# Attention A's output one tile ahead of the transposes on TensorE, row statistics ahead of the gates on VectorE

## The diff under test

PE starts an iteration with `aout` of tile `it`, and only then transposes the normalised tile `it - 1`. The first half of `v_proj` goes ahead of `ffn_h`, and the second half ahead of `ffn_tw`. DVE takes the row statistics of tile `it` right after its addition, and `gate_top` of tile `it - 1` behind them. No instruction is added or removed, and no buffer changes.

```diff
         for it in range(TC + 3):
+            if it < TC:
+                aout(it)
             if 1 <= it <= TC:
                 if it >= 3:
                     t.wait_ge(lnC.ev, it - 2)
                 norm_tp(ffB.app, it - 1, xab, ffB.tp, pTb)
-            if it < TC:
-                aout(it)
+            if it >= 3:
+                v_proj(it - 3, 0)
             if 1 <= it <= TC:
                 if it >= 2:
                     t.wait_ge(wf.acc, it - 1)
                 ffn_h(ffB, it - 1, pH)
-            if it >= 3:
-                v_proj(it - 3, 0)
             if it == TC + 1:
                 chunk(0)
                 chunk(1)
             if 2 <= it <= TC + 1:
                 t.wait_ge(ffB.xe, min(it, TC))
                 norm_tp(lnC.app, it - 2, xnb, lnC.mm, pTb)
-            if 1 <= it <= TC:
-                ffn_tw(ffB, it - 1, pW)
             if it >= 3:
                 v_proj(it - 3, 1)
             if 1 <= it <= TC:
+                ffn_tw(ffB, it - 1, pW)
                 bias_cols(it - 1)
                 ffn_o(ffB, it - 1)
...
                 v.tensor_tensor(xv, pA[:], xv, ALU.add).then_inc(ao.ev, 1)
-            if it >= 1:
-                gate_top(ffB, it - 1, pH)
-            if it < TC:
                 v.drain()
                 row_stats(xrow(it), mvB, it, ffB.st)
             if it >= 1:
+                gate_top(ffB, it - 1, pH)
                 gate_apply(ffB, it - 1, pH)
```

## The program it belongs to

```
x = x + attn_a(layernorm(x))     # k, v summed over the rows by circular convolution, unbound with q
x = x + ffn(layernorm(x))        # logits over 8 experts, top 2, softmax; h = x A; out = (h * w) B
x = x + attn_b(layernorm(x))     # x_norm = layernorm(x)*w + b; q, k from x_norm, v from x
x = x + ffn(layernorm(x))
```

## Baseline

| what | value |
|---|---|
| time, median of 3 runs | 1053.26 us (1052.71 to 1074.49) |
| the profiled execution: its own time | 1051.9 us |
| its span on the slowest core, core 6 | 1050.2 us |
| busy over the span: PE, ACT, DVE, POOL | 86%, 65%, 38%, 32% |
| the 16 additions of attention A's output (L1264) start | from 197.6 to 380.3 us |
| of these, the first three | 197.58, 209.84, 223.14 us |
| from 197 to 258 us: PE busy, granted PE clock | 40.05 us of 61, 0.83 |
| from 258 to 319 us: PE busy, granted PE clock | 51.21 us of 61, 1.00 |
| from 258 to 319 us: POOL, DVE, ACT busy | 33.75, 33.37, 29.92 us of 61 |

### One profiled run, no edit

One profiled execution on the slowest core, in us unless ns is written; L12 is line 12 of the kernel. 1 busy time (PEld: TensorE's weight loads), 2 busy tenths in 40 slices (PEclk: granted clock), 3 DMA queues, 4 the chain that ended last, 5 costly groups with the idle time before them and its releaser, 6 DMA issues.

```text
span 1050.2 us, 19039 instructions; the slowest of 8 cores (1042.1 to 1050.2 us)
## 1 busy us (share of the span) xinstructions
PE 902.7 (86%) x6331; PEld 372.3 (35%) x6374; DVE 402.9 (38%) x763; ACT 681.1 (65%) x736; POOL 337.7 (32%) x407
## 2 busy tenths in 40 slices
PE   4589969768888878799999998998999999998884
PEld 2254544324444434333333332333333333332232
DVE  5743010155555551243333332342354444433125
ACT  4630012234545455588999887899888888889952
POOL 3334000135655551954556555443000000000000
PEclk9999979879999999999999998999999999999997
DMA  7699019003344530222221055131112121211011
GB/s 220 153 168 57 7 56 215 20 21 101 121 125 139 156 123 21 62 62 62 62 62 42 22 99 104 42 93 52 41 43 80 41 81 41 81 42 41 1 61 81
DMA packets 35411, 81.48 MB, mean 78 GB/s; under 512 B 13555, under 2 KB 14067, under 8 KB 34294
## 3 DMA queue, kind: packets, MB, share of 16 engines
q1 hardware_dynamic: 19142, 68.70, 22.2%
q0 software_dynamic: 16176, 11.57, 8.5%
HBM read 73.72 MB, written 17.57 MB: 87 GB/s over the span
## 4 chain that ended last, share of the span: by engine, by line
PE 57%; ACT 12%; issue 8%; DVE 7%; DMA 5%; POOL 5%; DVEq 4%; SPq 0%; ACTq 0%; POOLq 0%; another core or an unknown queue 0%
PE pP L631 13%; PE pP L1022 10%; ACT xt L1560 10%; PE pA L1009 5%; PE pB L1009 5%; PE pA L836 3%; PE pP L771 3%; DVEq L1171 2%; PE pB L852 2%; DMA xt<-x 2%; POOL Wb L457 2%; DVE st L1169 1%; PE pB L820 1%; PE pB L710 1%; PE pA L820 1%
## 5 line engine op out<-in xcount | busy, mean ns | idle before, releaser
L1560 ACT ACTIVATE xt<-pB 128x1024 bf16<-128x1024 f32 x256 | 266.0, 1039 | 35.1 <-PE pB L1009 29.1
L1560 ACT ACTIVATE xt<-pA 128x1024 bf16<-128x1024 f32 x256 | 265.9, 1039 | 30.5 <-PE pA L1009 22.9
L1022 PE MATMUL pP<-xt,act 128*64 128x512 bf16 x1024 | 209.0, 405 | 0.7 <-ACT xt L1560 0.7
L631 PE MATMUL pP<-fmA,Wb 128*64 128x512 bf16 x768 | 117.5, 386 | 5.1 <-DVE act L1321 5.1
L1009 PE MATMUL pA<-act,act 64*128 64x512 bf16 x512 | 100.5, 386 | 18.3 <-ACT xt L1560 11.7
L1009 PE MATMUL pB<-act,act 64*128 64x512 bf16 x512 | 100.7, 388 | 8.4 <-ACT xt L1560 7.8
L468 POOL TENSOR_TENSOR rr<-rr,mhalf 128x16 f32<-128x16 f32 (+1 forms) x24 | 91.5, 3811 | 21.0 <-DVE rr L1294 20.3
L1022 PEld LDWEIGHTS pP<-xt,act 128*64 128x64 bf16 x1024 | 56.2, 106 | 117.2 <-issue 117.2
L344 POOL TENSOR_SCALAR veps<-mvD 128x1 f32<-128x1 f32 x16 | 3.5, 219 | 285.3 <-DVE mvD L1172 285.3
L492 POOL TENSOR_TENSOR handle<-act 128x512 bf16<-128x512 bf16 x48 | 49.8, 1038 | 127.0 <-DVE act L1321 83.7
L1321 DVE TENSOR_SCALAR act<-pP,qkb 128x512 bf16<-128x512 f32 x48 | 35.9, 748 | 87.5 <-PE pP L631 86.7
(11 more groups left out here) (193 smaller groups left out, 1202.9 us busy)
## 6 DMA issues: line engine op xcount, KB each, us to landing
xt<-x SPq DMA_DIRECT2D x32, 512.0 KB, 6.2
xb<-xt SPq DMA_DIRECT2D x16, 512.0 KB, 7.0
xt<-rn SPq DMA_DIRECT2D x16, 512.0 KB, 6.0
xt<-rn SPq DMA_DIRECT2D x32, 256.0 KB, 4.2
xt<-xb SPq DMA_DIRECT2D x16, 512.0 KB, 3.6
y<-xt SPq DMA_DIRECT2D x16, 512.0 KB, 2.6
act<-bWk SPq DMA_DIRECT2D x8, 512.0 KB, 5.0
act<-bWq SPq DMA_DIRECT2D x8, 512.0 KB, 5.2
```

The costliest lines, as they stand in the source:

```text
L631: mm = t.matmul(ps[64 * h:64 * h + 64, :], lhsT[:, 64 * h:64 * h + 64], rhs, start=start, stop=stop)
L1022: mm = t.matmul(pP1[64 * a:64 * a + 64, 512 * (b % 2):512 * (b % 2) + 512], act1[:, 1024 * sc + 128 * hp + 64 * a: 1024 * sc + 128 * hp + ...
L1560: s.activation(RB[:, 1024 * (i % 4):1024 * (i % 4) + 1024], psab(i)[:], AF.Sigmoid, bias=-THRESH * SHARP, scale=SHARP).then_inc(at.sg, 1)
```

## Timing with the edit

Run time went down by 1.7%.

The changed kernel takes 1032.7 us (runs of 1032.19, 1032.70 and 1034.41 us, against 1052.71 and 1053.26 us of the kernel before): a ratio of 0.9827, with a 95% interval from 0.981 to 0.9844, so some 18 us less. Between the runs listed the difference is some 20 us, between the two profiled executions 17.5 us (1051.9 less 1034.41). Runs in which the cores of a die ran at a lower clock are left out on both sides. The profiled execution took 1034.41 us, and its slowest core spans 1032.7 us.

A forecast was written before the change was run, and what follows sets the result against it. The prediction took a ring through all engines to bind the row-tile pass, and a next ring of 11.4 us a turn after the change. Saving 8 us over 13 turns plus 6 at the start, 14 us, gave 1039.5 us, between 1030 and 1047.

The forecast's parts named there:

- one term too small: Middle turns of the pass over row tiles: 0.6 us saved in each of 13 turns, 8 us of the forecast gain.
- a ring that opens: Pass over row tiles: transposes, attention A's output, addition, statistics, POOL's root, normalised tile, next transposes; 11.64 us a turn before.
- a wait that is filled at the start: Start of the pass: output 1 runs in PE's 6.11 us wait for the first normalised tile, worth about 6 us.
- a next ring that then sets the turn: POOL's copy, load of x, addition, gates, FFN output, second statistics, root, fold, copy: 22.8 us over two iterations, 11.4 a turn.
- PE's own order: PE's work, about 9.95 us a turn, plus some 0.9 idle behind the gates' transpose; not expected to set the turn.
- The 6.3 us for the load in it: Next ring: tile x lands 6.3 us after its issue behind POOL's weight copy, within the 6.9 us taken for that piece.
- The way to a slower end: Gates behind addition and statistics on DVE delay the FFN output, 1 us a turn, giving 1060 us; slower by over 2%: 0.02.

## Looking back

### Why the prediction was right, with one term too small and its limit misplaced

The forecast was 1039.5 us, between 1030 and 1047; the kernel takes 1032.7 us, a ratio of 0.9827 to before (0.981 to 0.9844). The gain of 14 us was forecast from a ring that opens, a wait that is filled at the start, and a next ring that then sets the turn. The first two are there. The third sets few of the turns: in most of them PE's own order is the limit, which the forecast had set aside, and so the gain came out at some 18 us.

**The main cause.** Before, PE transposed a normalised tile and only then computed the next tile's attention output, so each turn ran from the output through addition, statistics, root and normalised tile back to the output. The change takes the output out of that ring, and the reordered `v_proj` halves give PE work in the waits that then show. It takes both. With the output moved alone the kernel took 1049.32 us (ratio 0.9976); with everything but that move 1050.3 us (0.9985); with PE's whole order but DVE's old one 1039.44 us (0.9877); with all of it 0.9827. The two single parts together would give 0.4%, the whole gives 1.7%. In ten middle turns of the slowest core PE's waits fell from 19.0 to 11.6 us, which is 7.4 of the 8.3 us by which these turns got shorter. What each of the two `v_proj` moves brings by itself was not run.

**Why the lone move is not enough.** The output between the transposes and the expert logits had hidden ACT's 1.02 us copy of the transposes. Moved away alone, PE waited 13.2 us in ten turns for that copy and 6.7 to 8.7 us for the gated tile, and a middle turn took 12.12 to 12.34 us (12.12 or 12.13 us on all cores with the load of x issued earlier), against 11.90 to 12.11 us before. In the changed kernel a half of `v_proj` (1.89 us) stands in each of the two places. PE takes its matmuls in program order, which these waits show: it stood still for 1.3 us a turn ahead of a half of `v_proj` that in the changed kernel, put there, starts without a wait. The Trainium skill says so of the queues of ScalarE, VectorE and GpSimd and of the matmuls ("PSUM — Partial Sum Buffer", section "Engine vs sequencer instructions": matmuls start and complete in program order), and the trace agrees for PE with these 1.3 us.

**The start of the pass.** Forecast: the output fills a wait of 6.11 us for the first normalised tile, worth about 6 us over two turns. Measured on the slowest core: turns 1 and 2 fell from 25.56 to 19.27 us, 6.3 us. Turns 3 to 5 gave another 2.4 us. The output's move alone brought 4.4 us of these 8.7; the rest came only with both, since the reorders around it alone left turns 1 to 5 at 63.3 to 64.7 us, by core, against 63.7 to 64.2 us before. The clock has a part in it too: on the slowest core the second output was computed in 5.30 us, the first turn being granted 0.77 of full speed and taking 7.38 us; four other cores were granted full speed there and took 5.7 us.

**The middle turns, the term that was too small.** Forecast: the turn falls not to PE's own order (9.95 us of work and about 0.9 us of idle time behind the gates' transpose, so 10.85 us) but to the next ring, through POOL's weight copy, the load of x behind it, addition, gates, second statistics, fold and copy; that ring takes 22.8 us for two turns, so 11.4 us a turn against a mean of 12.0, 0.6 us saved in each of 13 turns. Measured: a middle turn takes 11.07 us against 11.90 on the slowest core (10.93 to 11.24 us on all), and turns 3 to 15 gave 10.7 us instead of 8. The step that was off is the choice of the ring over PE's order. On the slowest core PE's turn was 10.82 to 11.11 us (10.93 on average) in eight of ten turns, in which it waited for no gated tile; in the two others a load that landed late made the addition late, and PE waited 1.25 us for the gated tile. The load released nine of eleven middle additions, but only in those two turns did PE stand still for it.

With the load of x issued ahead of the weights it landed in 3.5 us, every addition waited for PE, and a turn took 10.89 us on all cores (1030.76 us in all, ratio 0.9797). So PE's order was sized well (10.85 forecast, 10.89 measured), and the ring adds 0.04 to 0.35 us to it, by core, where the forecast had 0.55 (11.4 less 10.85). With PE's order in the sum (1.15 us in each of 13 turns, and 6 at the start) the forecast's own numbers would have given some 1032 us. The measured time is inside the range because the two limits lie so close, and near its lower end because the wrong one was taken.

The ring itself was sized too long: in the trace after, from the copy's end at 268.29 us to the second copy's end after it at 290.38 us, it takes 22.1 us. Addition and first statistics took 2.9 us as forecast, gates to second statistics 6.4 (forecast 6.6), POOL's part 6.6 (forecast 6.4). The mis-sized piece is the copy's end to the addition that needs the load: 6.2 us where 6.9 was taken. The 6.3 us for the load in it held for this core in the kernel before, where the load landed in 5.4 to 6.7 us, by core; in the kernel after it landed in 5.4 to 5.7, on this core in 5.6. Why it landed sooner was not tested.

**The way to a slower end.** The forecast named it as the gates, which on DVE now come behind addition and statistics, delaying the FFN output by 1 us a turn. That is real where PE's order stays old: DVE's new order alone made the kernel 0.8% slower (1060.48 us), PE waiting for the gated tile up to 3.0 us at a time and a middle turn taking 12.8 to 13.1 us, of which some 0.55 us a turn came in turns at a lower granted clock. In the changed kernel PE waited for it in 2 of 10 turns, 2.5 us in all, because a half of `v_proj` now stands between the logits and the gated tile's transpose, behind the second transposes. With PE's new order DVE's new one is a gain: with DVE's old order put back alone the kernel took 1039.44 us, since the statistics then stand between the two gate steps and PE waited for the gated tile in all of ten turns.

**The picture of the kernel before** was close but not exact: the forecast ring of 11.64 us a turn stood beside turns of 11.64 to 12.29 us, because POOL started the root only when its weight copy was done: in the turn of 12.06 us that starts at 272.93 the statistics were ready at 276.14 us, the copy ran until 277.22 and the root started at 277.30; in the next, of 11.64 us, they were ready at 288.20 and the root started at 288.94. By program order that longer ring also passes from the normalised tile into the output, so the move opens both; the two were not tested apart.

### What to carry to other kernels

Ask of every in-order engine which instruction that could run already stands behind one that waits, and move it ahead; but first see what wait it was covering where it stood, and put other ready work there in the same change. Then a single part can look worthless (0.2%) or harmful (0.8% slower) and the whole be worth 1.7%. After a ring is opened, walk the next one piece by piece, and set it beside the busy engine's own order (work and the waits that stay): here the two differed by little, and the engine's order set most turns. That a load releases an instruction does not make it the limit; look whether the engine that sets the turn then waits. Here it did in two turns of ten, and swapping the load's issue with the one ahead of it brought the turn from between 10.93 and 11.24 us, by core, to 10.89 on all. A landing time read on one core and in one order can be theirs alone, so look at the other cores before it goes into a sum.

### What the runs showed of the hardware that was not expected

A small DVE instruction can stand still for nearly the whole of a POOL instruction. The sum of the two largest logits (L1180, 128 numbers) takes 0.16 us in most turns; in turns in which it met POOL's copy it took up to 0.81 us, and in the kernel before up to 1.03 us. The timeline of the kernel after, three places:

```profile
255.01 1.04 POOL L461 CAST act<-act 128x1024 bf16<-128x1024 f32 x1
...
255.45 0.62 DVE L1180 SCALAR_TENSOR_TENSOR nsum<-m 128x1 f32<-128x1 f32 x1
...
275.36 2.86 POOL L457 TENSOR_SCALAR Wb<-act,lnwc 128x1024 bf16<-128x1024 f32 x1
...
277.53 0.16 DVE L1180 SCALAR_TENSOR_TENSOR nsum<-m 128x1 f32<-128x1 f32 x1
...
354.68 1.04 POOL L461 CAST act<-act 128x1024 bf16<-128x1024 f32 x1
354.92 0.81 DVE L1180 SCALAR_TENSOR_TENSOR nsum<-m 128x1 f32<-128x1 f32 x1
```

The first and the last end with the copy (256.07 against 256.05 us, 355.73 against 355.72 us), and both times the addition had come late, after turns of 12.44 and 11.88 us. With the load of x issued earlier the two no longer met, and the instruction took 0.16 to 0.20 us in every turn of all cores. The Trainium skill describes this ("SBUF — State Buffer", section "SBUF: two separate sides"): VectorE with two inputs in SBUF and a GpSimd instruction that reads SBUF need the same pair of ports, and whichever starts first keeps it for its whole instruction. The trace agrees for the copy. For POOL's fold (L457) it does not: in eleven turns of the slowest core the instruction ran in 0.16 us inside the fold's 2.86 us, as in the middle place.

PE's granted clock in the first turn was not the same for the same work. Before the change the turn was granted 0.72 of full speed on the slowest core, and the eight transposes after a wait of 6.11 us took 1.01 us at 0.50, the level of 1.2 GHz; after the change, behind an output that PE had just computed, they took 0.62 us at 1.00, the level of 2.4 GHz (first the window before, then the one after, in the columns as above):

```profile
203.40:204.60 1.20, 1.01 (x8) 0.99 (x10) 0.00 (x0) 0.00 (x0) 1.20 (x1) 0.50 0.00 0
204.40:205.20 0.80, 0.72 (x9) 0.45 (x8) 0.46 (x1) 0.00 (x0) 0.80 (x2) 1.00 0.00 0
```

But after the change four cores were granted 1.00 through the first turn, and the second output took 3.61 us on core 0; four were granted 0.77, and it took 5.30 us on core 6, behind the same wait of 1.55 us. With DVE's order alone changed PE's waits grew and the middle turns on the slowest core were granted 0.93, where the changed kernel's were granted 1.00.
